# Value products of an eight-head attention with the turned exponentials as weights and v as the moving operand

**Profile.** How to read it: one execution, slowest core, us unless ns; L and a number is a source line. 1 busy time by engine, 2 the same in 40 slices (tenths; PEclk the granted TensorE clock), 3 DMA queues, 4 the chain that set the end, 5 groups by cost and what they waited for, 6 DMA issues and landing times.

```text
span 286.1 us, 7209 instructions
## 1 busy us (share of the span) xinstructions
PE 240.9 (84%) x2199; PEld 219.5 (77%) x2200; DVE 182.7 (64%) x573; ACT 148.8 (52%) x461; POOL 112.5 (39%) x141
## 2 busy tenths in 40 slices
PE   3799899999999989798698999999999999994000
PEld 3687678887777777687687999999999999993000
DVE  1354789989898787666754656666656657551280
ACT  3246777778766777111006555555565555551052
POOL 7200002112031220320052767676777777743150
PEclk9999999999999999959969999999999999999555
DMA  5468474765665670002010111111121211220821
GB/s 145 130 94 192 106 180 105 207 165 131 141 156 137 148 172 22 2 18 22 2 32 15 48 48 48 46 46 46 46 46 46 55 46 46 43 41 28 261 105 74
DMA packets 42654, 24.62 MB, mean 86 GB/s; under 512 B 22358, under 2 KB 36646, under 8 KB 42630
## 3 DMA queue, kind: packets, MB, share of 16 engines
q1 hardware_dynamic: 40134, 19.17, 27.6%
q0 software_dynamic: 2496, 5.16, 7.1%
HBM read 16.49 MB, written 7.82 MB: 85 GB/s over the span
## 4 chain that ended last, share of the span: by engine, by line
PE 53%; DVE 16%; DMA 15%; SPq 5%; issue 4%; ACT 4%; POOL 1%; ACTq 0%; POOLq 0%; DVEq 0%
PE bank L669 24%; PE bank L678 12%; DMA qk_t<-qk_dram 6%; DMA qk_dram<-qk_sb 4%; PE bank L553 4%; DMA w_sb<-y_dram 2%; DMA c_rows<-in_ctx 2%; DVE least_score L925 2%; PE bank L446 2%; PE bank L663 1%; ACT e_sb L744 1%; PE bank L400 1%; SPq L310 1%; DVE qk_sb L913 1%; PE bank L459 1%
## 5 line engine op out<-in xcount | busy, mean ns | idle before, releaser
L1340 POOL DMA_INDIRECT xg<-x_dram,from_row x39 | 40.6, 1042 | 32.1 <-DVE from_row L1204 16.3
L1240 DVE TENSOR_TENSOR inner<-gated,bank 128x512 f32<-128x512 f32 x39 | 26.8, 687 | 39.0 <-PE bank L669 35.4
L1345 POOL DMA_INDIRECT y_dram<-y_sb,to_row x39 | 38.4, 985 | 23.6 <-DVE y_sb L1247 23.6
L678 PE MATMUL bank<-w_sb,inner 128*128 x312 | 41.4, 276 | 1.0 <-DVE y_sb L1247 0.7
L1305 POOL TENSOR_TENSOR rstd<-var,exponent 128x1 f32<-128x1 f32 x16 | 8.7, 543 | 81.4 <-DVE var L988 81.4
L744 ACT ACTIVATE e_sb<-bank,least_score 128x128 f32<-128x128 f32 x128 | 35.7, 378 | 9.6 <-DVE least_score L925 9.4
L861 ACT ACTIVATE gated<-bank 128x512 f32<-128x512 f32 x39 | 23.3, 597 | 31.3 <-PE bank L669 31.3
L669 PE MATMUL bank<-xg_t,above 128*128 128x128 f32 x320 | 39.1, 275 | 0.4 <-ACT xg_t L844 0.4
L678 PEld LDWEIGHTS bank<-w_sb,inner 128*128 128x128 f32 x312 | 37.9, 192 | 1.4 <-issue 1.4
L669 PE MATMUL bank<-xg_t,tied 128*128 128x128 f32 x304 | 37.1, 275 | 1.3 <-ACT xg_t L844 1.3
L669 PEld LDWEIGHTS bank<-xg_t,above 128*128 128x128 f32 x320 | 37.3, 192 | 0.8 <-issue 0.8
(11 more groups left out here) (172 smaller groups left out, 414.7 us busy)
## 6 DMA issues: line engine op xcount, KB each, us to landing
qk_dram<-qk_sb SPq DMA_DIRECT2D x8, 256.0 KB, 2.0
qk_t<-qk_dram SPq DMA_DIRECT2D x16, 128.0 KB, 3.7
w_sb<-in_L_ffn_w1s SPq DMA_DIRECT2D x8, 256.0 KB, 3.6
w_sb<-in_L_ffn_w3s SPq DMA_DIRECT2D x8, 256.0 KB, 3.6
w_sb<-in_L_ffn_w2s SPq DMA_DIRECT2D x8, 256.0 KB, 4.5
w_sb<-y_dram SPq DMA_DIRECT2D x8, 256.0 KB, 6.4
x_all<-in_x SPq DMA_DIRECT2D x8, 128.0 KB, 3.8
v_dram<-v_sb SPq DMA_DIRECT2D x8, 128.0 KB, 2.0
```

The costliest lines, as they stand in the source:

```text
L678: mm = pe.matmul(Y_SLOT, inner[slot][:, c * 128:(c + 1) * 128], w2_sb[:, bass.ds(expert, 1), c, :].rearrange("i a h -> i (a h)"), start=(c ...
L1240: dve.tensor_tensor(inner[slot][:, :], gated[slot][:, :], HID3[slot][:, :], ALU.mult).then_inc(inner_made, 1)
L1340: pool.indirect_dma_start(out=xg[at][:, :], out_offset=None, in_=x2_dram.rearrange("b t e -> (b t) e"), in_offset=bass.IndirectOffsetOnAxi ...
L1345: pool.indirect_dma_start(out=y_dram, out_offset=bass.IndirectOffsetOnAxis(ap=to_row[:, s:s + 1], axis=0), in_=y_sb[s % 2][:, :], in_offse ...
```

**Old kernel.**

- median of 3 runs: 285.77 us (285.3 to 286.29)
- the profiled execution: 287.9 us, its span 286.1 us
- PE busy over the span: 240.9 us, 84%
- PE weight loads (PEld): 219.5 us, 77%
- DVE busy: 182.7 us, 64%
- ACT busy: 148.8 us, 52%
- granted TensorE clock, mean: 0.939

**Reference program.**

```python
# x: (16, 128, 128) float32; 8 heads of D = 16; everything in float32
q, k, v = projections(x)                       # each (16, 8, 128, 16) after the split in heads
q, k = rope(q), rope(k)
attn = softmax(q @ k.T / sqrt(8))              # (16, 8, 128, 128)
out = attn @ v                                 # the stage that is changed
x = layernorm(x + row_linear(out, Wo))
x = layernorm(x + cross_attention(ctx_1024, x, Wq))
out = layernorm(x + mixture_of_8_experts_top_2(x))
```

**Modification.** The weights and the moving operand of the value products are swapped: `e_t` of a head (128 keys by 128 queries) is loaded as weights, and the 32 columns of `v_h` stream. The result has the queries on the partitions and is written straight into `AV_T`, where the turned copy used to go. `AV`, `av_sb`, `copy_av` and `turn_av` go. The products move to where `turn_av` stood in TensorE's order; after the last pair `cross_times_v(6)` comes ahead of `times_v(7, 1)`. The semaphores `av_copied` and `avt_ps` go: `turn_x` and `turn_x2` wait for the copies that free `ROWS_T`, and `normalise_heads` and the logits' copy wait for `av_ps`.

```diff
             def times_v(u, b):
                 slot, N = u % 2, 2 * u + b
                 pe.wait_ge(v_placed[slot], 16 * H * (u // 2 + 1))
-                pe.wait_ge(et_sb, 2 * N + 2)
-                if b == 1:
-                    pe.wait_ge(av_copied, N)
-                elif u >= 2:
-                    pe.wait_ge(x2t_sb, u - 1)
-                else:
-                    pe.wait_ge(xt_sb, u + 4)
-                for g in range(2):
-                    for h in range(4):
-                        mm = pe.matmul(AV[32 * h:32 * (h + 1), g * 128:(g + 1) * 128], v_h[slot][:, b, g * 4 + h, :], e_t[g][:, h, :], start=True, stop=True)
-                mm.then_inc(av_ps, 1)
-
-            def turn_av(u, b):
-
-                N = 2 * u + b
                 if u + 2 < PAIRS:
                     pe.wait_ge(rope_parts, 2 * (u + 2) + 1 + b)
                 else:
                     pe.wait_ge(y_added, N - 1)
-                pe.wait_ge(av_copied, N + 1)
                 for g in range(2):
-                    mm = pe.transpose(AV_T[b][:, 128 * g:128 * (g + 1)], av_sb[b][:, 128 * g:128 * (g + 1)], ident)
-                mm.then_inc(avt_ps, 1)
+                    pe.wait_ge(et_sb, 2 * N + g + 1)
+                    for h in range(4):
+                        at = 2 * D * (4 * g + h)
+                        mm = pe.matmul(AV_T[b][:, at:at + 2 * D], e_t[g][:, h, :], v_h[slot][:, b, g * 4 + h, :], start=True, stop=True)
+                mm.then_inc(av_ps, 1)
...
                 scores(u, 0)
-                if u >= 1:
-                    times_v(u - 1, 1)
                 if u >= 2:
                     cross_times_v(u - 2)
...
                 if u >= 1:
-                    turn_av(u - 1, 1)
+                    times_v(u - 1, 1)
                 turn_e(u, 0)
...
-                times_v(u, 0)
                 if u >= 1:
                     cross_turn(u - 1)
                 if u >= 2:
                     route(u - 2)
-                turn_av(u, 0)
+                times_v(u, 0)
...
-            def copy_av(u, b):
-                N = 2 * u + b
-                act.wait_ge(av_ps, N + 1)
-                if N >= 2:
-                    act.wait_ge(avt_ps, N - 1)
-                act.copy(av_sb[b][:, :], AV).then_inc(av_copied, 1)
...
                 if u >= 2:
-                    dve.wait_ge(avt_ps, 2 * u + 1)
+                    dve.wait_ge(av_ps, 2 * u + 1)
                     keep_logits(u - 2)
```

More of the change, by code:

```diff
@@ L122, in build @@
         e_t = two(sb, "e_t", [128, 4, 128])
-        av_sb = two(sb, "av_sb", [128, 256])
         o_rcp = sb("o_rcp", [128, H])
@@ L183, in build @@
         MIX_A, MIX_B = MIX[:, 0:256], MIX[:, 256:512]
-        AV, WO_T, ROWS_T = OUTS[:, 0:256], OUTS[:, 0:128], OUTS[:, 256:512]
+        WO_T, ROWS_T = OUTS[:, 0:128], OUTS[:, 256:512]
         AV_T = [PROJ[:, 256:512], PROJ_ROT[:, 256:512]]
@@ L208, in build @@
         et_ps, et_sb, av_ps, rcp_made, o_made = sem("et_ps"), sem("et_sb"), sem("av_ps"), sem("rcp_made"), sem("o_made")
-        av_copied, avt_ps = sem("av_copied"), sem("avt_ps")
         y_ps, y_added, stats1_made, mv1_made, rstd1_made, x1_made = (
@@ L405, in turn_x @@
                 pe.wait_ge(x_in[n], 16)
-                if n >= 4:
-                    pe.wait_ge(av_copied, 2 * (n - 3))
+                if n >= 6:
+                    pe.wait_ge(x2t_sb, n - 5)
                 elif n >= 1:
@@ L526, in turn_x2 @@
                     pe.wait_ge(xt_sb, u + 6)
-                elif u + 1 < PAIRS:
-                    pe.wait_ge(av_copied, 2 * u + 4)
                 else:
@@ L624, in _ @@
                     cross_turn_e(u - 1)
+            cross_times_v(6)
             times_v(7, 1)
-            cross_times_v(6)
-            turn_av(7, 1)
             stay_busy(TURN[1], 4)
@@ L799, in _ @@
             for u in range(PAIRS):
-                if u >= 1:
-                    copy_av(u - 1, 1)
                 exp(u, 0)
@@ L812, in _ @@
                 exp(u, 2)
-                copy_av(u, 0)
                 if u >= 1:
@@ L822, in _ @@
                     cross_copy_e(u - 1)
-            copy_av(7, 1)
             cross_copy_x1(7)
@@ L962, in normalise_heads @@
                 N = 2 * u + b
-                dve.wait_ge(avt_ps, N + 1)
+                dve.wait_ge(av_ps, N + 1)
                 av = AV_T[b].rearrange("q (h c) -> q h c", h=H)
```

**Effect.** The kernel now needs 4.7% more time.

The changed kernel takes 299.98 us (median of 6 runs, 298.05 to 304.9), against 286.03 us before (6 runs): the ratio is 1.0467, with a 95% interval of 1.0396 to 1.0538. It is slower by about 14 us, where 293.5 was forecast and 298.5 was the upper end. The ratio is that of the means, without the one run of 304.9 us, which fell in a slower state of the chip (the medians alone give 1.0488). The profiled execution took 300.45 us, its span is 298.6 us.

A forecast was written before the change was run, and what follows sets the result against it. PE and DVE were taken to share the bound in the attention stage. A loss of 1.0 to 1.3 us a pair, 7 to 9 over seven pairs, less perhaps 0.5 in the last, gave 293.5 us, between 288.5 and 298.5.

The forecast's parts named there:

- The copy that goes is worth nothing, as ScalarE has room: Attention stage: removing ACT's 0.39 us copy, twice a pair, counts as nothing, since ACT isn't the bound and little waited behind it.
- Sixteen full loads need 1.6 to 1.9 us: New value products on PE: full 128 by 128 weight loads come 0.10 to 0.12 us apart, judged by the routing's loads.
- The gain in work: PE per sequence: new loads against roughly 0.6 to 0.8 us removed add 0.9 to 1.1 us, about 2 us a pair.
- VectorE is held back in the second half of a pair by the semaphore that the logits' copy shares with the products: Second half of a pair: products end near 64.9, where DVE read the logits at 63.99; DVE some 0.8 us late.
- A pair loses 1.0 to 1.3 us, since part of the added work falls into gaps and into VectorE's slack, over seven pairs 7 to 9 us: Attention pairs: of about 2 us added PE work, gaps and DVE's slack leave 1.0 to 1.3 us; seven pairs, 7 to 9.
- The last pair gives back 0.5 us with the missing copy: Last attention pair: without the copy, perhaps 0.5 us comes back.
- The clock was put at nothing: Granted TensorE clock: the prediction has no term for it and adds no time for a change in it.
- The way to the other side: Full loads hide behind the previous short stream, and the last pair's chain loses the copy's latency: 285.0 us; chance of faster 0.06.

**Why the prediction was right in its direction and wrong in its size.**

The main cause of the measured 14 us is TensorE's time for loading the exponentials as weights. Loading 128 columns sixteen times took 1.87 us a sequence, where 32 columns sixteen times had taken 0.38 and the turning back's loads 0.20, and TensorE, already busy 11.72 of 12 us in this stage, could hide only about a third of it. Two runs show it from both sides: with every second head's exponentials left out of the products, and so half of the loads, but order, place and streamed columns as they are, the kernel took 288.08 us, in place of 299.98; and the kernel before, given eight idle full loads a sequence, took 298.01 us, in place of 285.97.

The 16 sequences go in 8 pairs, and the last pair has no pair behind it. The forecast was 8 us for the seven pairs and -0.5 for the last, 7.5 in all. In the traces the last reciprocal of the attention comes 14.2 us later, 6.7 more than that, where the medians miss 293.5 by 6.5. Point by point:

- **The copy that goes is worth nothing, as ScalarE has room.** Right. With the exponentials of three heads in four left out, and so a quarter of the loads, so that the products' loads took 0.53 us, about what the old ones and the turning back took, the kernel stood at 284.63 us against 285.97, ratio 0.9968 with 0.9936 to 1.0001. Copy, turning and new place together bring between nothing and 1.8 us.
- **Sixteen full loads need 1.6 to 1.9 us.** Right: 1.87 us, one each 0.11 us apart ((1.87 - 0.19) over 15, one load alone taking 0.192), the same with 32, 64 and 128 streamed columns. By that spacing the load sets the pace and the short stream of v saves nothing. The gain in work, put at 0.9 to 1.1 us a sequence, was 1.29 by the loads (1.87 against 0.38 and 0.20) and 0.90 by the matmuls (1.95 against 0.64 and 0.41). The Trainium skill, page TensorE: Matmul & The Clock Gate, section LDWEIGHTS (loading the stationary operand), gives the time of a load as its columns over 1.2 in nanoseconds, whatever the rows; worked out, that is an estimate of 107 ns for 128 columns. The spacing of these loads, 0.11 us, agrees with it; that of the scores' loads, treated below, does not.
- **VectorE is held back in the second half of a pair by the semaphore that the logits' copy shares with the products.** Right in kind: VectorE waited 10.1 us there, six times, where it was 1.0 before. The forecast was 0.8 us late each time; in the pair read above the way from x1, the normalised rows that TensorE turns ahead of the products, to the logits grew by 1.1 us (2.75 for 1.63).
- **A pair loses 1.0 to 1.3 us, since part of the added work falls into gaps and into VectorE's slack, over seven pairs 7 to 9 us.** Somewhat too low: 10.95 us over seven pairs. Up to 1.7 of them are the clock's (next point but one). Six of the eight pairs had the full clock and lost 1.30 us each on average; between the rotary sums of three of them it was 1.53 (13.65 for 12.12). Each full load showed in the length of a pair with 0.060 to 0.073 us of its 0.11, in the runs with 4, 8 and 16 loads a sequence and in the one with idle loads alike.
- **The last pair gives back 0.5 us with the missing copy.** This is the step that failed: the last pair lost 3.24 us (12.85 against 9.61 between the reciprocals), 3.7 from the forecast. At most 1.7 of it is the clock. The kernel before with eight idle loads added a sequence lost 1.97 us in its last pair at full clock, about the whole 1.8 us of its added loads, where its other pairs lost 1.40 on average: in the last pair, added TensorE work is hidden least. Nor did the missing copy give anything back: from the start of the very last products' loads to the reciprocal it took 2.02 us, where the old products, the copy and the turning back took 1.69, and VectorE waited 2.79 us for it (1.52 before).
- **The clock was put at nothing, without a reason.** This failed too. Two falls to half clock (1.2 GHz), of 3.4 us each, lie in the changed kernel's attention, in the third pair from 55.8 us and in the last from 124.1 us, and none in that of the kernel before. Those two pairs lost 3.13 and 3.24 us, the other six 1.30 on average. Time at half clock costs at most half its length, so this is at most 3.4 us of the 14. The kernel before with idle loads added lost 12 us with no such fall, hence the main loss needs no clock. No run varies the clock alone, so its exact share stays open.
- **The way to the other side was that full loads hide behind the stream before, as the scores' do.** They did not. The scores' sixteen loads have 128 columns too and took 0.97 us, half of the products' 1.87, so 0.05 us apart ((0.97 - 0.19) over 15) where the products' are 0.11; but they take 16 rows each and alternate between two groups of rows. The same page of the Trainium skill, section The mechanism, says that a load overlaps a running matmul only when their row groups differ. The two spacings agree with that, but no run here separates the alternating groups from the smaller number of rows.

What the products' place did, by itself, stays open in part. Moved back to the old place, right behind the scores, the new products made the kernel slower, 313.52 us, at a mean granted clock of 0.883 to 0.886 (0.925 to 0.938 in the changed kernel). So the new place is the better one for these products, and it is not what costs the 14 us.

**What to carry to other kernels.**

Before swapping the weights and the moving operand, count loads times their columns: the swap turned sixteen loads of 32 columns into sixteen of 128, and on an engine that is already full that cost more than the copy and the turning back that it saved. A step that is taken off an engine with room, here ScalarE, is worth close to nothing, while work put on the full one showed for about two thirds even with three pairs interleaved around it. Cost the last turn of such a loop by itself, as least is left there to hide behind: here one pair of eight held 3.24 of the 14.2 us that the attention lost.

**What was not expected of the hardware.**

- Products with weights on all 128 rows came 0.11 us apart whether 32, 64 or 128 columns streamed: sixteen loads in 1.87 us, eight in 0.97, four in 0.53.
- The granted clock fell to half on a TensorE with next to no idle time. With the new products at the old place, PE was busy 12.00 of 12 us at full clock from 90 to 102 us and 11.89 of 12 from 102 to 114, where the clock fell between 103 and 104 and was 0.57 on average; in all that kernel was 13.5 us slower than the changed one, with the same instructions in another order. What in that order brings the clock down stays open.
